# Attention with a thinned TensorE queue and the value pass of a chunk run whole

## What was changed

The three semaphores with which GpSimd reports its copies become one, `s_stage`, counted in GpSimd's order by a third register. TensorE waits on it once ahead of two scores. In a quarter whose two scores could be freed together (`both`) one wait on `s_pr` stands for two; in the other (`one_by_one`) two are kept. Values to wait for are carried on from one wait to the next by additions (`snap`), which stand behind a wait in the place of `settle`. A block's maxima lose their wait for keys. Both halves of a chunk's value pass run one after the other, with no wait of their own but in the last body, after every second quarter: first body, loop body and last body are written anew in this order. GpSimd adds 2 at once where a copy for the maxima is left out.

```diff
                 self.reg_e, self.reg_k = eng.alloc_register("entries"), eng.alloc_register("key_blocks")
-                eng.reg_mov(self.reg_e, 0)
-                eng.reg_mov(self.reg_k, 0)
+                self.reg_z = eng.alloc_register("staged")
+                for reg in (self.reg_e, self.reg_k, self.reg_z):
+                    eng.reg_mov(reg, 0)
...
+                self.eng.reg_add(self.reg_z, self.reg_z, self.n * 6)
...
-            def maxima_keys(e, staged, m, slot):
-
-                if m % 2 == 0:
-                    pe.wait_ge(s_km, staged * 2 + (PRIME + m // 2 + 1))
-                pe.wait_ge(s_mr, e + (PRIME - 1))
-                settle(pe)
-
-            def maxima_half(g, m, slot, hh):
+            def maxima(g, m, slot, entries=1):
+
                 j = m // 2
                 for i in range(2):
                     sub = 2 * (m % 2) + i
-                    last = mm(ps_m[:, slot, hh, ITER * i:ITER * i + ITER],
-                              qm[half(hh), g, j, 128 * sub:128 * sub + 128], km[half(hh), j, :],
-                              start=True, stop=True)
-                return last
-
-            def maxima_block(g, e, staged, m, slot):
-                maxima_keys(e, staged, m, slot)
-                maxima_half(g, m, slot, 1)
-                maxima_half(g, m, slot, 0).then_inc(s_mx, 1)
+                    for hh in range(2):
+                        last = mm(ps_m[:, slot, hh, ITER * i:ITER * i + ITER],
+                                  qm[half(hh), g, j, 128 * sub:128 * sub + 128], km[half(hh), j, :],
+                                  start=True, stop=True)
+                last.then_inc(s_mx, entries)
...
-                def score(it, p, hh, banks, freed):
-
+                def score(p, hh, banks=None):
                     c, jj = p // 2, p % 2
-                    if jj == 0 and hh == 0:
-                        pe.wait_ge(s_ks, (k + it) * 2 + (PRIME + c + 1))
-                    pe.wait_ge(s_pr, pr + it * 8 + freed)
-                    settle(pe)
-                    mm(ps_s[:, banks[hh], :], ks[half(hh), c, jj, :], qe[half(hh), g, jj, :],
+                    mm(ps_s[:, (banks or PAIR_BANKS)[p][hh], :], ks[half(hh), c, jj, :], qe[half(hh), g, jj, :],
                        start=True, stop=True).then_inc(s_sc, 1)
 
-                FREED = [(3, 3), (4, 5), (7, 7), (8, 9)]
-
-                def quarter(it, p, more, banks=None, freed=None, entries=1):
-                    banks, freed = banks or PAIR_BANKS[p], freed or FREED[p]
-                    for hh in range(2):
-                        score(it, p, hh, banks, freed[hh])
-                    if more:
-                        maxima_keys(*more[1:])
-                        maxima_half(more[0], more[3], more[4], 0)
-                        maxima_half(more[0], more[3], more[4], 1).then_inc(s_mx, entries)
-
-                def values(it, c, part, end=False):
-                    if part == 0:
-                        pe.wait_ge(s_vs, (k + it) * 2 + (PRIME + c + 1))
-                        pe.wait_ge(s_pr, pr + it * 8 + (4 * c + 8))
-                        settle(pe)
+                def values(c, part, end=False):
...
-                def first_body():
-                    local_values()
-                    quarter(0, 2, block_of(1, 2, 2))
-                    values(0, 0, 0)
-                    quarter(0, 3, block_of(1, 3, 3))
-                    pe.wait_ge(s_mr, ex + (PRIME - 1))
-                    settle(pe)
-                    turn_sums()
-                    values(0, 0, 1)
-                    quarter(1, 0, block_of(2, 0, 5, 1))
-                    values(0, 1, 0)
-                    quarter(1, 1, block_of(2, 1, 6, 0), entries=2 - g)
-                    if g == 0:
-                        pe.wait_ge(s_on, PRIME + U + 1)
-                        pe.wait_ge(s_mr, ex + (PRIME + (2 if ahead else 1)))
-                        settle(pe)
-                        turn_outputs()
+                def both(p, more, windows, freed, staged, entry, following):
+
+                    pe.wait_ge(s_pr, freed)
+                    staged = pe.snap(staged)
+                    pe.wait_ge(s_stage, staged)
+                    entry = pe.snap(entry)
+                    for hh in range(2):
+                        score(p, hh)
+                    if more:
+                        pe.wait_ge(s_mr, entry)
+                        following = pe.snap(following)
+                        maxima(*more)
                     else:
-                        pe.wait_ge(s_onc, PRIME + T + 1)
-                        pe.wait_ge(s_mr, ex + (PRIME + (2 if ahead else 0)))
-                        settle(pe)
-                        projection()
-
-                def body(it):
-                    values(it - 1, 1, 1)
-                    quarter(it, 2, block_of(it + 1, 2, it * 4 + 4))
-                    values(it, 0, 0)
-                    if g == 0:
-                        pe.wait_ge(s_onc, PRIME + T + 1)
-                    quarter(it, 3, block_of(it + 1, 3, it * 4 + 5))
-                    values(it, 0, 1)
-                    quarter(it + 1, 0, block_of(it + 2, 0, it * 4 + 6))
-                    values(it, 1, 0)
-                    quarter(it + 1, 1, block_of(it + 2, 1, it * 4 + 7))
+                        following = pe.snap(following)
+                    if windows:
+                        windows()
+                    return staged, entry, following
+
+                def one_by_one(p, c, more, windows, made, entry, following):
+
+                    pe.wait_ge(s_pr, made)
+                    freed = pe.snap(made + 1)
+                    score(p, 0)
+                    pe.wait_ge(s_pr, freed)
+                    entry = pe.snap(entry)
+                    score(p, 1)
+                    if more:
+                        pe.wait_ge(s_mr, entry)
+                        following = pe.snap(following(freed))
+                        maxima(*more)
+                    else:
+                        following = pe.snap(following(freed))
+                    if windows:
+                        windows()
+                    return entry, following
+
+                def body(it, at_e, late, m3_entries, after1, windows):
+
+                    more = lambda m, slot, entries=1: (1 - g, m, slot, entries) if ahead else None
+                    early = None if windows else more
+                    late_slot = lambda m: m % 2 if late == 1 else 1 - m
+                    freed = pe.snap(pr + it * 8 + 7)
+                    staged, entry, made = both(2, more(2, 0), None, freed, z + it * 6 + (PRIME + 5),
+                                               at_e + (PRIME - 1), freed + 1)
+                    entry, freed = one_by_one(3, 0, more(3, 1, m3_entries), None, made, entry + 1, lambda v: v + 2)
+                    if after1:
+                        after1()
+                    for part in range(2):
+                        values(0, part)
+                    staged, entry, made = both(0, early and early(0, late_slot(0)), windows and windows[0], freed,
+                                               staged + 3, entry + late, freed + 1)
+                    entry, freed = one_by_one(1, 1, early and early(1, late_slot(1), 2 - g if late == 2 else 1),
+                                              windows and windows[1], made, entry + 1, lambda v: v + 2)
+                    for part in range(2):
+                        values(1, part)
...
+                body(0, e + 2, 2, 1, sums, None)
...
+                    body(it, e + it * 4 + 4, 1, 1, None, None)
+                body(n - 2, e + (n * 4 - 4), 1, 1 if ahead2 else 3, None,
+                     [(lambda j=j: maxima_windows(T + 1, g, e + (n * 4 - 2), j)) if ahead2 else (lambda: None)
+                      for j in range(2)])
...
+                at = pe.snap(pr + n * 8)
+                pe.wait_ge(s_pr, at)
+                staged = pe.snap(z + n * 6 + (PRIME - 1))
+                pe.wait_ge(s_stage, staged)
+                entry = pe.snap(e + (n * 4 + (PRIME - 1)))
+                for hh in range(2):
+                    score(2, hh, END_BANKS)
                 if ahead2:
-                    maxima_windows(T + 1, g, e + (n * 4 - 2), 0)
-                values(end, 1, 0)
-                quarter(n - 1, 1, None)
+                    pe.wait_ge(s_mr, entry)
+                    entry = pe.snap(entry + 1)
+                    maxima(g, 0, 0)
+                values(0, 0)
+                if ahead:
+                    turn_maxima(U + 1, at)
+                values(0, 1)
                 if ahead2:
-                    maxima_windows(T + 1, g, e + (n * 4 - 2), 1)
-
-                end = n - 1
-                after = pe.snap(pr + (n * 8 + 4))
-                later = lambda m: (g, e + (n * 4 + m), k + n * 2, m, m % 2) if ahead2 else None
-                values(end - 1, 1, 1)
-                quarter(end, 2, later(0), END_BANKS[2], (6, 8))
-                if ahead:
```

(201 more changed lines are left out.)

## What the kernel has to compute

```python
h = tok(x, ...)                        # [8, 4096, 64]
h = h + attn(layernorm(h), w_qkv, w_proj, b_proj)
h = h + ffn(layernorm(h), ...)
# attn: 8 heads of 8 features
density = (std(x, -1) + grad) * 0.5
high_info = density > mean(density) + 0.5 * std(density)
local = abs(pos[None, :] - pos[:, None]) < 16
mask = where(local | high_info, 0, -1e10)      # a local band, and the marked tokens
attn = softmax(einsum('bhid,bhjd->bhij', q, k) * scale + mask)
out = einsum('bhij,bhjd->bhid', attn, v) @ w_proj + b_proj
```

## Baseline

| | before |
|---|---|
| median of 3 runs | 7,835.03 us |
| profiled execution, its own time | 7,838.36 us |
| its span | 7,836.1 us |
| TensorE busy | 6,070.9 us (77%) |
| VectorE busy | 4,946.2 us (63%) |
| ScalarE busy | 4,285.1 us (55%) |
| GpSimd busy | 2,536.1 us (32%) |
| granted TensorE clock, mean | 0.841 |

### One profiled run, no edit

The page is one execution under the profiler, slowest core; times in us unless marked ns, Lnnn a source line. Parts: engine busy times, 40 slices in busy tenths (PEclk is TensorE's granted clock), DMA queues, the critical chain, the costliest instruction groups (busy, mean ns, idle before and its releaser), DMA issues. The chain is left out here.

```text
span 7836.1 us, 227725 instructions
## 1 busy us (share of the span) xinstructions
PE 6070.9 (77%) x65070; PEld 2716.2 (35%) x65071; DVE 4946.2 (63%) x5231; ACT 4285.1 (55%) x7527; POOL 2536.1 (32%) x5214
## 2 busy tenths in 40 slices
PE   1231879588888888888888888888888888864998
PEld 1111657233333333333333333333333333332554
DVE  5666334477677767775776766777677667744554
ACT  0000435266667656765666667566567756652443
POOL 5555750122222222222222222222222222201888
PEclk6565555699899989998998999899899989976999
DMA  4441877311010001001110111111100101110000
GB/s 73 85 77 22 225 195 161 71 36 23 21 32 21 20 18 32 22 20 31 23 24 22 35 23 24 31 23 24 30 22 20 23 19 23 24 42 14 27 27 29
DMA packets 673653, 336.26 MB, mean 43 GB/s; under 512 B 536840, under 2 KB 611656, under 8 KB 672456
## 3 DMA queue, kind: packets, MB, share of 16 engines
q1 hardware_dynamic: 598984, 300.70, 17.3%
q10 hardware_dynamic: 65792, 16.78, 1.0%
q0 software_dynamic: 8192, 8.40, 0.4%
HBM read 186.35 MB, written 136.85 MB: 41 GB/s over the span
## 5 line engine op out<-in xcount | busy, mean ns | idle before, releaser
L1349 DVE TENSOR_REDUCE a_mx<-a_ps_m 128x1024 f32 (+1 forms) x2752 | 3270.6, 1222 | 1281.4 <-PE a_ps_m L1013 1253.7
L1293 ACT ACTIVATE a_probs<-a_ps_s 128x512 f32<-128x512 f32 x5504 | 2982.3, 595 | 1036.7 <-PE a_ps_s L1118 1025.3
L1139 PE MATMUL a_ps_o<-a_probs,a_vs 128*9 128x256 f32 x22016 | 1752.6, 386 | 23.7 <-ACT a_probs L1293 4.1
L1118 PE MATMUL a_ps_s<-a_qe,a_ks 64*128 64x512 bf16 x5504 | 1372.0, 398 | 155.3 <-ACT a_probs L1281 84.9
L1013 PE MATMUL a_ps_m<-a_km,a_qm 64*128 64x256 bf16 x11008 | 1178.9, 290 | 179.3 <-DVE a_mx L1349 91.7
L1480 POOL COPY a_ks<-a_kc 128x256 bf16 x1376 | 550.6, 400 | 2212.4 <-PE a_ps_s L1118 1825.1
L1474 POOL COPY a_km<-a_kc 128x256 bf16 x1376 | 550.5, 400 | 1483.2 <-PE a_ps_m L1013 1227.4
L1118 PEld LDWEIGHTS a_ps_s<-a_qe,a_ks 64*128 64x128 bf16 x5504 | 398.4, 94 | 1384.9 <-issue 1316.4
L1013 PEld LDWEIGHTS a_ps_m<-a_km,a_qm 64*128 64x128 bf16 x11008 | 463.8, 96 | 770.2 <-issue 705.5
L1139 PEld LDWEIGHTS a_ps_o<-a_probs,a_vs 128*9 128x9 f32 x22016 | 365.1, 88 | 542.1 <-issue 515.5
L1281 ACT ACTIVATE a_probs<-a_ps_s 96x512 f32<-96x512 f32 x512 | 275.8, 588 | 478.2 <-PE a_ps_o L1139 294.5
(11 more groups left out here) (245 smaller groups left out, 6592.3 us busy)
## 6 DMA issues: line engine op xcount, KB each, us to landing
op_dram<-part SPq DMA_DIRECT2D x224, 256.0 KB
v_dram<-vt SPq DMA_DIRECT2D x64, 288.0 KB, 5.1
a_kl<-op_dram SPq DMA_DIRECT2D x256, 68.0 KB
op_dram<-part SPq DMA_DIRECT2D x32, 512.0 KB
a_qm<-op_dram SPq DMA_DIRECT2D x256, 64.0 KB, 2.0
a_qe<-op_dram SPq DMA_DIRECT2D x256, 64.0 KB, 1.9
xs<-in_x SPq DMA_DIRECT2D x16, 1008.0 KB
a_vl<-v_dram SPq DMA_DIRECT2D x128, 72.0 KB, 2.6
```

The source lines that it names most:

```text
L1118: mm(ps_s[:, banks[hh], :], ks[half(hh), c, jj, :], qe[half(hh), g, jj, :], start=True, stop=True).then_inc(s_sc, 1)
L1139: last = mm(ps_o[32 * h:32 * h + VW, n0:n0 + Q // 2], vs[:, c, VW * h:VW * h + VW], probs[:, c, h, n0:n0 + Q // 2], start=False, stop=end, ...
L1293: nc.scalar.activation(probs[:, c, 2 * jj + hh, :], ps_s[:, banks[hh], :], ACT.Exp).then_inc(s_pr, 1)
L1349: v.tensor_reduce(out, ps_m[:, slot, :, :].rearrange("p hh (i n) -> p hh i n", i=2), AX.X, ALU.max).then_inc(s_mr, entries)
```

## Measured

Slower: a run takes 3.5% more time than it did.

The kernel after takes 8,115.93 us (median of 4 runs, 8,078.30 to 8,132.64), the kernel before 7,837.22 us beside it: 1.035 times as long, 95% interval 1.031 to 1.039. It is slower by about 280 us (279), where 80 us less were forecast.

What follows compares the result with a forecast made beforehand. The prediction took TensorE with its queue, in a ring with ScalarE, to bound the loop. 0.04 us less per half body times 1,376 chunks, some 55 us, plus 25 us at unit ends, gave 7,755 us, range 7,610 to 7,900.

Steps and rivals of the forecast that it cites:

- a ring with ScalarE: Loop over key blocks: TensorE with its queue and ScalarE wait on each other, with only three score banks; body 5.70 us.
- the sum of the loop: Half a loop body, score pair to score pair: four parts summing to 2.81 us in place of 2.85.
- The term for the queue: Half a loop body, from second score to maxima: about 0.25 us, with most of the queue work removed.
- the one from maxima to values: Half a loop body, from the maxima to the value matmuls: 0.30 us, where 0.34 was read before.
- the one for the sixteen value matmuls: Half a loop body, from values to next score: 0.98 us for sixteen where eight took 0.55.
- the unit's ends: Start and end of each unit, outside the loop: waits are thinned there too, put at another 25 us less.
- The other side that was named: Loop: queue still needs 0.40 us from second score to maxima, half body 2.96 us, kernel near 7,985 us; slower given 0.29.

## Review

### Why the prediction was wrong

The forecast was 7,755 us, faster by 1%; measured were 8,115.93 us, slower by 3.5% (3.1 to 3.9%), outside the range of 7,610 to 7,900.

**The main cause.** Running the value pass whole costs more than the thinned queue gives. With the new queue and the half passes put back between the quarters the kernel took 7,696.57 us, 419 us less than with the pass whole; with the old queue and the pass whole it took 8,071.73 us, 230 us more than before. The thinned queue with half passes is a gain of 145 us, and the order takes it and some 275 us more. Putting the halves back in each unit's first body alone gave 7,897.07 us, so 219 of the 419 us lie there and 200 in the later bodies. Part of the 419 is the low clock that the whole pass brings with it, as told below.

**Right: what bounds the loop.** The prediction had TensorE with its queue in a ring with ScalarE, and VectorE below. With the half passes and the thin queue a body takes 4.66 us, in which VectorE is busy for all 4.66.

**Right in direction: the sum of the loop.** Forecast was a half body of 2.81 us in place of 2.85, so 0.08 us less a body. One body that was read step by step took 2.68 us a half. Over the 285 loop bodies of units that are not the last of an image, cut at the first exponential of a block's third score pair, the mean went from 5.40 to 5.36 us: 0.04 less. The term for the queue was too large (0.25 us from second score to maxima; 0.08 measured), the one from maxima to values too small (0.30; 0.45 measured), and the one for the sixteen value matmuls was right (0.98 and 0.98). But this sum hid a loss behind the gain. These are the mean bodies by queue and order, all at 2.4 GHz:

| loop body, us | half passes | whole pass |
|---|---|---|
| old queue | 5.40 | 5.74 |
| new queue | 4.75 | 5.36 |

(Cut at the fourth pair, the old queue with half passes comes to 5.53 us and the other three stay within about 0.01, since in that kernel the first loop body of a unit is shorter than the rest: 5.23 and 5.52 us at the first cut.) The queue alone is worth 0.65 us a body, and the whole pass takes 0.61 of it back: TensorE waits 0.34 us for the exponential ahead of the second score, where half a value pass stood before, and the pass then stands ahead of the next score, while ScalarE idles 0.61 us. In this order most of the gain was not to be had.

**The step that failed: the price of everything outside the loop.** The prediction put the unit's ends at "another 25 us" less. They were not read from rows at all, and the loop's 0.04 us a half body was multiplied by all 1,376 chunks, though only 2.4 bodies of a unit run in the loop. Cut at the same exponentials, the loop gave 9 us in sum, the turn from one unit to the next 4, and the stretches ahead of the loop lost 299, of which 189 in half a body: from the third score pair of block 0 to block 1. Two things meet there.

First, the order is worse in that place than in the loop. The transposed sums, which wait for VectorE, and then both halves of the pass stand ahead of the next score. At 2.4 GHz throughout this stretch takes 3.41 us before (mean of 64 units) and 3.7 to 3.8 with the pass whole (3.71 in the 8 such units of the kernel after, 3.68 in 83 units of the kernel with matmuls added at the units' starts). With the new queue and half passes it takes 3.29 (16 units), so the order costs 0.42 us here, against 0.30 for half a body in the loop.

Second, the clock. In 59 of the 120 units that are not last in their image, the whole stretch ran at 1.2 GHz and took 5.41 us; before, none did. The mean over the 120 units is 4.93 us (3.46 before): 0.30 us is the difference of the two kernels at full clock, and 1.22 us is what the units below full clock add, an estimate of 36 and some 145 us in sum. In 57 of the 59 units the fall of the clock begins at the change of units or between there and block 0's third score pair, where TensorE waits several times for ScalarE and, in every second unit, at the branch that closes the loop over units; 2.4 GHz comes back while the first body runs. Only 16 of the 59 stand behind that branch (the profile has TensorE idle there for some 2.9 us, with no releaser); the other 43 have no branch ahead of them. Two parts of the change act together here: the whole pass, and the wait that holds a unit's first two scores until the third exponential. With half passes and that wait no unit had the stretch wholly at 1.2 GHz, with the whole pass on the old queue, which lacks the wait, 18 had, with the new queue and the whole pass but the wait undone 19, with both 59. With only that wait undone the kernel took 7,995.52 us, 120 us less, though the wait itself is about 0.4 us a unit, or 47 us. That the clock costs by itself is shown by the kernel with work added: 4 constant matmuls at the start of 120 units and 8 at the end of 56, nothing removed, and it took 8,028.13 us, 88 us less than the kernel after; with the 8 alone it took 8,120.23. With the 4 added, the stretch was at full clock in 83 of the 120 units, at a mean of 3.68 us, and of the units without a branch ahead none had it wholly at 1.2 GHz any more.

The Trainium skill, "TensorE: Matmul & The Clock Gate", Part 1, "What's actually happening", says that the throttled state is the default and that activity releases it; the run with added matmuls agrees, since with work put into a wait TensorE kept 2.4 GHz in more units (83 in place of 8). The same page, "Terms", prices a throttled time at one minus the clock's ratio, half of it here. By the traces attention spent 877 us at 1.2 GHz before and 1,737 after; an estimate by that page would be 430 us for the difference of 860, where the kernel as a whole lost 279. Between the kernel after and the one with the added matmuls the traces show 1,737 and 1,122 us, and the times differ by 88 us plus the about 100 us that the added work cost, against 308 by the rule, an estimate too: here the measurement decides, and the rule prices too much. TensorE stands idle in 240 of the 1,737 us and in 176 of the 1,122, so its idle time explains only a part of the difference; the rest stays open.

**The other side that was named.** The prediction's way to a slower kernel was a queue that still needs 0.40 us behind the second score, 7,985 us. The time did go to that side, but not that way: the queue step fell to 0.08 us.

**The two parts are not additive.** The whole pass costs 230 us on the old queue and 419 on the new. In the loop the whole pass costs 0.34 us a body on the old queue and 0.61 on the new, some 77 us over 285 bodies, and with the new queue it meets the merged first wait, whose undoing gave 120 us. An estimate from these two is 197 us for the difference of 189, if the merged wait costs nothing beside half passes, which no run shows. That the old queue's steps hid a part of the pass is argued from these bodies and not shown by a run either.

What stays open: how much of the merged wait's harm would remain with half passes everywhere. The kernel with the half passes keeps the merged wait, its clock is 0.88 against 0.92, and the split wait was not tried in that combination. Nor was the last block's new order tried alone; by the traces its stretch took 31 us more than before with half passes elsewhere, and 4 less in the kernel after.

### What to carry to other kernels

When two engines feed each other through few buffers, work of the one that does not depend on the other belongs into the wait between them, in pieces; gathered into one block it lengthened the ring here, by 0.34 us a body with the old queue and by 0.61 with the new. Price a change in each kind of place where the code runs (loop body, first and last body, turn) from rows of that place, and not with the loop's number times the count.
